# Feed-forward rows turned as float32 with the rounding constant in them, which ScalarE's copy takes off

### Which function is being tuned?

```python
def activation_quant(x):
    scale = 127.0 / jnp.clip(jnp.max(jnp.abs(x), axis=-1, keepdims=True), EPS)
    return jnp.clip(jnp.round(x * scale), -128, 127) / scale

def bitlinear158(x, w):          # DIM 512, INNER 2048
    xn = simple_rms_norm(x)
    xq = ste(xn, activation_quant(xn))
    wq = ste(w, weight_quant(w))
    return jnp.einsum('bsi,oi->bso', xq, wq)

h = jax.nn.gelu(bitlinear158(x, w1), approximate=False)
h = jax.nn.gelu(h, approximate=False)
return bitlinear158(h, w2)
```

### What was edited?

VectorE's third pass and its bf16 buffer `hqt` go. TensorE turns the float32 row itself, the constant still in it, in four groups of four blocks instead of two groups of eight, since a bank of 2 KB a partition holds four float32 blocks; the two banks are used in turn, and from the third group on each waits for the copy of the group two before it. ScalarE's copy becomes an activation that adds `less_round` (-12582912) and writes bf16, four times 512 values a row instead of two times 1024.

```diff
-        hqt = sb("hqt", [P, 2, INNER], BF16)
         hq = sb("hq", [P, 2, IT, P], BF16)
...
-        hq_ps = [fb[i][:, :].bitcast(BF16) for i in (6, 0)]
+        hq_ps = [fb[i] for i in (6, 0)]
...
             def hidden(t):
                 pe.wait_ge(dv_hq, t + 1)
-                for i in range(2):
-                    if t:
-                        pe.wait_ge(hq_placed, 2 * t + i - 1)
-                    for j in range(8):
-                        n = 8 * i + j
-                        mm = nc.tensor.transpose(hq_ps[i][:, j * P:(j + 1) * P], hqt[:, t % 2, n * P:(n + 1) * P], k.identb[:, :])
+                for i in range(4):
+                    if 4 * t + i >= 2:
+                        pe.wait_ge(hq_placed, 4 * t + i - 1)
+                    for j in range(4):
+                        n = 4 * i + j
+                        mm = nc.tensor.transpose(hq_ps[i % 2][:, j * P:(j + 1) * P], rows[t][:, n * P:(n + 1) * P], k.ident[:, :])
                     mm.then_inc(pe_hq, 1)
 
             def down(t):
-                pe.wait_ge(hq_placed, 2 * t + 2)
+                pe.wait_ge(hq_placed, 4 * t + 4)
...
             def first(t):
...
                     if o == 0 and t >= 3:
-                        act.wait_ge(dv_hq, t - 2)
+                        act.wait_ge(pe_hq, 4 * (t - 2))
...
             def placed(t):
-                for i in range(2):
-                    act.wait_ge(pe_hq, 2 * t + i + 1)
-                    nc.scalar.copy(hq[:, t % 2, 8 * i:8 * i + 8, :].rearrange("p j e -> p (j e)"), hq_ps[i][:, :]).then_inc(hq_placed, 1)
+                for i in range(4):
+                    act.wait_ge(pe_hq, 4 * t + i + 1)
+                    nc.scalar.activation(hq[:, t % 2, 4 * i:4 * i + 4, :].rearrange("p j e -> p (j e)"), hq_ps[i % 2][:, :], ACT.Identity,
+                                         bias=k.less_round[:, 0:1]).then_inc(hq_placed, 1)
...
-            link = Link(v, dv_order, TT + 6 + TT + TT * 9, 0)
+            link = Link(v, dv_order, TT + 6 + TT + TT * 8, 0)
...
             def second(t):
                 link(nc.vector.tensor_scalar(row, row, sc[:, 1, 7, t:t + 1], ROUND, ALU.mult, ALU.add))
-                link(nc.vector.tensor_scalar(row, row, ROUND + 127.0, ROUND - 128.0, ALU.min, ALU.max))
-                if t >= 2:
-                    v.wait_ge(pe_hq, 2 * t - 2)
-                nc.vector.tensor_scalar(hqt[:, t % 2, :], row, ROUND, None, ALU.subtract).then_inc(dv_hq, 1)
+                nc.vector.tensor_scalar(row, row, ROUND + 127.0, ROUND - 128.0, ALU.min, ALU.max).then_inc(dv_hq, 1)
```

### What did one profiled run look like?

One profiled execution on the slowest core, in us unless ns is written; L12 is line 12 of the kernel. 1 busy time (PEld: TensorE's weight loads), 2 busy tenths in 40 slices (PEclk: granted clock), 3 DMA queues, 4 the chain that ended last, 5 costly groups with the idle time before them and its releaser, 6 DMA issues. The chain is left out here.

```text
span 549.0 us, 7249 instructions; the slowest of 8 cores (542.2 to 549.0 us)
## 1 busy us (share of the span) xinstructions
PE 431.4 (79%) x2630; PEld 243.7 (44%) x2630; DVE 392.6 (72%) x637; ACT 258.8 (47%) x444; POOL 225.0 (41%) x214
## 2 busy tenths in 40 slices
PE   0188998868877887998256487599995899999977
PEld 0033443344544655543222244244882456565646
DVE  5998799836687898668898999405245876768542
ACT  4433624580336557392779994311114344544521
POOL 4863645545355656665142332004042633333200
PEclk9998988969767665789767788788995889999998
DMA  7991002000770000610390000394035000000001
GB/s 184 316 253 34 1 16 29 0 0 1 208 234 1 22 2 3 239 68 0 118 341 0 3 0 1 108 319 111 0 77 154 1 2 0 1 2 1 2 1 38
DMA packets 11944, 39.67 MB, mean 72 GB/s; under 512 B 4164, under 2 KB 6596, under 8 KB 10244
## 3 DMA queue, kind: packets, MB, share of 16 engines
q1 hardware_dynamic: 11620, 33.96, 21.7%
q10 hardware_dynamic: 288, 5.24, 2.9%
HBM read 35.33 MB, written 0.72 MB: 66 GB/s over the span
## 5 line engine op out<-in xcount | busy, mean ns | idle before, releaser
L570 PE MATMUL m_bank<-cin,big 128*128 128x512 f32 (+1 forms) x88 | 47.2, 683 | 24.3 <-DVE cin L247 24.3
L1915 POOL TENSOR_SCALAR work<-work,a_total 128x128 f32<-128x128 f32 (+3 forms) x64 | 35.6, 558 | 66.0 <-DVE a_total L1964 66.0
L1880 ACT ACTIVATE work<-a_bank,a_nmax 128x128 f32<-128x128 f32 (+3 forms) x64 | 33.7, 527 | 58.1 <-DVE a_nmax L1959 57.6
L1959 DVE TENSOR_REDUCE a_nmax<-a_bank 128x1 f32<-128x128 f32 (+3 forms) x64 | 30.9, 484 | 20.5 <-PE a_bank L1776 20.3
L898 ACT ACTIVATE m_late<-m_bank 128x512 f32<-128x512 f32 x32 | 18.9, 594 | 50.8 <-PE m_bank L671 50.7
L570 PEld LDWEIGHTS m_bank<-cin,big 128*128 128x128 f32 (+1 forms) x88 | 17.8, 210 | 51.8 <-issue 45.8
L220 DVE TENSOR_TENSOR_SCAN work<-dve_bank,edges,work 128x512 f32<-128x512 f32 x32 | 39.8, 1272 | 0.6
L220 DVE TENSOR_TENSOR_SCAN work<-dve_bank,work 128x512 f32<-128x512 f32 x32 | 37.7, 1206 | 0.9 <-POOL work L165 0.9
L1774 PE MATMUL a_bank<-a_keys,a_q 64*128 64x128 f32 (+3 forms) x128 | 29.6, 544 | 9.8 <-ACT work L1880 9.8
L570 PE MATMUL m_diag<-cin,big 128*128 128x512 f32 x64 | 32.4, 648 | 1.7 <-ACT m_y L833 1.7
L1818 PE MATMUL a_bank<-a_q,big 128*128 128x256 f32 x128 | 33.2, 387 | 0.2 <-ACT a_q L1868 0.2
(11 more groups left out here) (308 smaller groups left out, 1050.2 us busy)
## 6 DMA issues: line engine op xcount, KB each, us to landing
big<-in_w1T SPq DMA_DIRECT2D x1, 4096.0 KB, 21.8
work<-in_w2T SPq DMA_DIRECT2D x2, 2048.0 KB, 8.7
wq<-in_wq SPq DMA_DIRECT2D x1, 4096.0 KB, 20.4
big<-in_wo ACTq DMA_DIRECT2D x1, 4096.0 KB, 22.6
big<-in_winT SPq DMA_DIRECT2D x1, 2688.0 KB, 18.2
big<-in_winT SPq DMA_DIRECT2D x1, 2048.0 KB, 20.9
m_wout<-in_woutT SPq DMA_DIRECT2D x1, 2048.0 KB
m_y<-in_fT SPq DMA_DIRECT2D x4, 256.0 KB, 5.0
```

The costliest lines, as they stand in the source:

```text
L570: mm = nc.tensor.matmul(out[0:width, :], win[:, i, first:first + width], cin[:, i, :], start=(i == 0), stop=(i == CT - 1))
L1880: nc.scalar.activation(probs[:, n % NP_, 0:w], bank[n % 3][:, 0:w], ACT.Exp, bias=nmax[:, n % 8:n % 8 + 1], accum_out=total[:, n % 8:n % 8 ...
L1915: nc.gpsimd.tensor_scalar(probs[:, n % NP_, 0:w], probs[:, n % NP_, 0:w], total[:, n % 8:n % 8 + 1], 1.0, ALU.mult, ALU.mult).then_inc(poo ...
L1959: nc.vector.tensor_reduce(nmax[:, n % 8:n % 8 + 1], bank[n % 3][:, 0:w], AX.X, ALU.max, negate=True).then_inc(dv_max, 1)
```

### How long did it take before?

| | us |
|---|---|
| median of 3 runs | 548.62 (546.55 to 549.52) |
| the profiled execution, its own time | 550.77 |
| its span, slowest core (8 cores: 542.2 to 549.0) | 549.0 |
| busy over the span: TensorE, VectorE, ScalarE, GpSimd | 431.4, 392.6, 258.8, 225.0 |
| busy in 290 to 300: TensorE, VectorE, ScalarE | 6.24, 7.98, 9.90; granted clock 0.84 |
| busy in 300 to 310 | 3.83, 9.72, 9.11; granted clock 0.67 |
| busy in 310 to 320 | 7.11, 9.82, 9.90; granted clock 0.84 |
| busy in 320 to 330 | 8.20, 9.69, 9.71; granted clock 0.95 |
| busy in 330 to 340 | 7.30, 9.62, 4.44; granted clock 0.83 |
| busy in 340 to 350 | 4.39, 9.37, 6.09; granted clock 0.92 |

### What was predicted before the run?

It took the order of queued work in the first feed-forward stage to decide, VectorE and ScalarE both being busy; 4.6 us, carried from 3 to 7, added to 548.6 gave 553.2 us, 8 in 10 between 548.8 and 557.5.

### Did it help?

Run time went up by 1.1%.

The changed kernel took 553.41 us, median of 4 runs (552.50 to 554.86), beside 547.59 us for the kernel before (545.97 to 549.52): a ratio of 1.0107, with a 95% interval of 1.0062 to 1.0153. It is slower by 5.8 us. In some executions of any of these kernels several cores of one half of the chip show a mean granted clock of about 0.8 instead of 0.85 and take longer; the ratios leave those executions out.

The account below looks back on a forecast made before the run.

Parts of the forecast that it names:

- The 4.6 us: First layer's feed-forward stage: the lengthening carried to its end, taken from 3 to 7 us and added to 548.6 us.
- the down product of row 0: TensorE, feed-forward stage: the first down product moves from 318.78 to some 327, as row 1's transposes block too.
- float32 transposes: TensorE, feed-forward stage: four last 0.60 us, costing about 0.5 us more per row than the 16 of before.
- VectorE's freed time: Feed-forward stage: four VectorE passes of 1.23 us removed, 4.9 us in all, not by itself shortening the stage.
- The prediction's other side: Stage end set by VectorE's chain and 4.90 us of idle, blocked transposes fit slack: 546.1 us; faster by over 0.5%: 0.09.
- Row 3's Gelu: ScalarE, feed-forward stage: 2.5 to 3.5 us late, since row 3's up products begin only at about 316.
- Row 0's copies: ScalarE, feed-forward stage: four f32 instructions of about 0.65 us instead of two lasting 1.91, some 0.8 us more per row.
- the output scaling behind it: ScalarE's first output scaling, queued behind the first down product, goes from 325.4 to about 331.
- the idle time before row 3's copies: ScalarE, feed-forward stage: 4.90 us of idle before row 3's copies absorbs part of the delay.

### Why was the prediction right?

The forecast was 553.2 us, slower; measured were 553.41 us, a ratio of 1.0107 (1.0062 to 1.0153). The direction and the mechanism held. That the two times agree within 0.2 us is luck: the forecast was 4.6 us added to a median before of 548.62, and measured were 5.8 us above one of 547.59. The 4.6 us were picked from a stated 3 to 7, not added up from terms.

**The main cause.** The float32 rows block TensorE's queue in two places. A bank holds four float32 blocks instead of eight bf16 ones, so from the third group on TensorE waits for a copy that ScalarE does only after a whole row's Gelu and Square; the up products of row 3 and the down product of row 0 stand behind it. In the changed kernel TensorE waits 3.62 and 4.46 us there. The feed-forward stage grew from 82.3 to 87.7 us on the least affected cores. With the kernel before given only the changed kernel's four groups in two banks, still in bf16 and still with VectorE's third pass, the stage took 85.65 us: 3.4 of the 5.5 us come with the wait and the lower clock that follows it. With the changed kernel's work kept and TensorE's order alone altered, three of row 3's up products ahead of row 0's transposes and row 0's down product ahead of row 1's, it took 82.65 us, and 547.11 us in all beside 546.83 (ratio 1.0002, 0.9975 to 1.0029). So the order gives back 5.1 of the 5.5 us. Whether it would also make the kernel before faster was not run; the 5.1 us are what it gives back, not a measure of the wait.

On what a bank holds, the Trainium skill, "PSUM — Partial Sum Buffer", section "The four PSUM rules", says that the output of one matmul fits in one bank of 2 KiB, or 512 float32 values. The diff shows the consequence (four blocks of 128 float32 columns to a bank) and the two waits show its price.

**The rival, in part.** The rival cause is the added work itself: four ScalarE instructions a row instead of two, and float32 transposes. That it costs the 5.5 us wherever it stands is refuted by the altered order: all the work was there, and the stage was 0.4 us longer than before. That the work is free is not shown. The kernel before with four copies a row instead of two took 82.25 us in the stage, no more than before, but there the longer copies fell into a wait: before, ScalarE stood idle 1.6 to 2.6 us behind row 3's copies, and 1.3 us on most cores of that run. In the altered order the copies of row 3 ended 74.3 us into the stage instead of 71.4 to 72.4, 1.9 to 2.9 us later.

**VectorE's freed time.** Four passes of 1.23 us went. In the kernel before, VectorE's chain did end last: its last scans, then GpSimd's addition, which ended 73.9 us after TensorE's first instruction of the stage (74.7 on core 4) and which ScalarE awaited. The change brought that addition to 70.3 us, and in the altered order to 68.9. It bought nothing, as forecast, because ScalarE's copies of row 3 then ended last, at 79.4 us in the changed kernel and 74.3 in the altered order, where VectorE also stood idle 4.77 us for a TensorE transpose. Since those copies ended at 71.4 to 72.4 us before, the freed passes alone would have had some 1.6 to 2.6 us to win, an estimate from ScalarE's wait of before; no run takes them away without the float32 work. The prediction's other side, that VectorE's chain sets the end and 2.5 us are gained, was thus right about the kernel before; it failed on the copies, which ended 7.1 us later on core 2.

**What was mis-sized, and cancelled.**

- Row 3's Gelu was forecast 2.5 to 3.5 us late. Its first part began at 318.55 instead of 315.74, 2.8 us later, and the second Gelu behind it at 322.37 instead of 318.29, some 4 us later. Row 0's copies took 3.42 us where 0.8 us over the 1.91 of before was forecast, the up products 1.07 and 0.69 us more.
- The down product of row 0 was forecast at some 327 and came at 328.71; the output scaling behind it at about 331, and came at 332.86, 7.5 us later than before.
- The float32 transposes were taken at 0.5 us a row more, from four in 0.60 us against sixteen bf16 ones in 1.89; but the 0.60 stands where the granted clock was 1.00 and the 1.89 where it was 0.54. Sixteen last 2.1 us at the full clock (1.04 for each eight) where sixteen bf16 ones last 1.07, and 1.97 for each eight at the half clock. With the two banks in turn in both, the step from bf16 with VectorE's third pass to float32 without it cost a net 2.1 us of stage. No run has it apart from the freed pass.
- Against these, ScalarE's idle time at the end of the stage absorbed about 2 us. Counted from the stage's start, on core 2 its output scaling of row 0 was 7.2 us late (65.45 instead of 58.22), that of row 2 only 5.3 us (81.99 instead of 76.65). The forecast let the idle time before row 3's copies absorb a part; it fell from 5.26 to 3.58 us. As much came from a wait that the forecast did not name: the 1.63 us for GpSimd's addition, which fell to nothing.

**The clock.** TensorE was idle for 6.87 us, then worked for 3.6 us, then idle again for 3.62 us. Stretches after (core 2; busy of TensorE, of its loads, VectorE, ScalarE, GpSimd, then the granted clock):

```profile
310.00:315.00 5.00, 1.38 (x7) 0.97 (x6) 4.89 (x6) 4.93 (x6) 0.00 (x0) 0.50 0.01 2
315.00:320.00 5.00, 5.00 (x18) 2.80 (x18) 4.90 (x7) 2.45 (x5) 2.79 (x3) 0.55 0.01 2
```

and the same before (core 0, whose stage began 1.8 us earlier in its trace; core 4 had 0.91 and 0.77):

```profile
310.00:315.00 5.00, 2.95 (x12) 1.10 (x11) 4.93 (x5) 4.97 (x7) 0.00 (x0) 0.91 0.00 2
315.00:320.00 5.00, 4.95 (x35) 2.65 (x34) 4.93 (x6) 4.94 (x5) 2.07 (x3) 1.00 0.00 0
```

Before, the transposes and up products followed each other and the clock rose to 0.91 and 1.00; after, it stayed near 0.5, the lower of its two levels (1.2 GHz of 2.4), through the very products that ScalarE waited for. The Trainium skill, "TensorE: Matmul & The Clock Gate", section "What's actually happening", says that the throttled state is the default and activity releases it; these stretches agree, 0.50 after the idle time, 1.00 in 320 to 325, 0.66 in 325 to 330, after the second wait, and 1.00 again from 330 on. The four cores that needed 1.5 to 2.2 us more than the others differ in that: there the two down products behind the second cut took 8.73 to 9.22 us, on the other four 7.14 to 7.59. No run has the wait without the lower clock behind it, so the 3.4 us are the price of both.

### What carries over to other kernels?

Before an operation is moved between engines to relieve the busiest, look at what its new form does to the buffers between them: twice as wide values in the same banks turned a block of work that ran through into one that waits in mid-queue for an engine which is elsewhere for a whole row. An in-order queue makes all that stands behind such a wait late, needed or not (here by 3.62 and 4.46 us), so work that others await belongs ahead of it. Before calling added work free or freed time worthless, look which engine's chain ends the stage last, and by how much the next one trails: here 1.6 to 2.6 us. Where whole times scatter, the length of the one stage that the change touches, core by core, still tells kernels apart: most cores agree within 0.1 us, single ones lie 1 to 2 us above.

### What did the runs show of the hardware?

- Two ScalarE copies of 1024 bf16 values from a bank last 1.91 us, four of 512 last 2.03: splitting them costs 0.12 us.
- A float32 transpose of 128x128 costs 1.7 to 1.8 times a bf16 one: eight last 1.04 against 0.61 us at the full clock, 1.97 against 1.09 at the half.
- Within one execution of the changed kernel the stage took 87.7 us on four cores and 89.2 to 89.9 on the others; in another, 87.7 on seven and 90.0 on one. In the first, the down products behind the idle time took 7.57 us on core 2 and 9.22 on core 4, with a granted clock of 1.00 and 0.77 in the stretch from 330 to 335.
